# Windows of a filter loaded from a position-major grid in memory instead of cut by transposes on TensorE

**Trace summary.** How to read it: one execution, slowest core, us unless ns; L and a number is a source line. 1 busy time by engine, 2 the same in 40 slices (tenths; PEclk the granted TensorE clock), 3 DMA queues, 4 the chain that set the end, 5 groups by cost and what they waited for, 6 DMA issues and landing times.

```text
span 548.6 us, 7809 instructions; the slowest of 8 cores (540.7 to 548.6 us)
## 1 busy us (share of the span) xinstructions
PE 502.3 (92%) x2963; PEld 438.8 (80%) x2963; DVE 331.4 (60%) x738; ACT 229.2 (42%) x398; POOL 150.5 (27%) x254
## 2 busy tenths in 40 slices
PE   0399979888999999999999999888999999999996
PEld 0255979877588888898999999877588888999996
DVE  5662567894531278987654658894631367665564
ACT  0421523473330025675655533473430035765563
POOL 8310164665251001202060044664260001200000
PEclk9989989999999999999998999999999999999998
DMA  8640821000101113000321100000100000010102
GB/s 207 200 162 16 231 103 74 1 0 23 41 18 32 50 39 116 2 24 16 108 100 54 39 1 0 2 1 23 43 17 5 1 1 1 1 39 0 40 1 78
DMA packets 16790, 26.18 MB, mean 48 GB/s; under 512 B 5229, under 2 KB 6013, under 8 KB 16753
## 3 DMA queue, kind: packets, MB, share of 16 engines
q1 hardware_dynamic: 11553, 17.20, 10.2%
q10 hardware_dynamic: 5200, 8.48, 4.9%
HBM read 19.10 MB, written 4.90 MB: 44 GB/s over the span
## 4 chain that ended last, share of the span: by engine, by line
PE 70%; DVE 15%; DMA 5%; POOL 5%; ACT 2%; issue 2%; SPq 0%; ACTq 0%; DVEq 0%; POOLq 0%
PE psum L1573 63%; PE psum L1863 6%; DMA reg_a<-in_w2T 3%; DVE reg_f_r L415 1%; DVE reg_y L1129 1%; POOL reg_y L678 1%; DVE reg_a_r L1373 1%; DVE reg_a L1312 1%; DVE reg_f_r L1453 1%; DVE reg_m_r L1373 1%; DMA reg_m<-agent_scratch 1%; ACT reg_a L809 1%; POOL reg_m L662 1%; POOL reg_m L661 1%; DVE reg_y L1296 1%
## 5 line engine op out<-in xcount | busy, mean ns | idle before, releaser
L1453 DVE TENSOR_TENSOR reg_f_r<-psum,reg_f_r 117x512 fp32r<-117x512 f32 x90 | 61.9, 689 | 64.0 <-ACT reg_f_r L809 63.8
L809 ACT ACTIVATE reg_f_r<-psum 117x512 fp32r<-117x512 f32 x90 | 53.7, 598 | 58.8 <-PE psum L1863 58.1
L1573 PEld LDWEIGHTS psum<-op_dn,reg_y 128*128 128x128 f32 x512 | 67.6, 193 | 6.2 <-DVE reg_y L1487 0.7
L1573 PE MATMUL psum<-reg_a_r,reg_f_r 128*128 128x392 f32 x264 | 65.5, 348 | 4.2 <-DVE reg_a_r L1373 2.8
L1573 PE MATMUL psum<-op_dn,reg_y 128*128 128x117 f32 (+5 forms) x512 | 67.2, 274 | 0.0
L1573 PE MATMUL psum<-reg_f_r,op_up 119*128 119x512 f32 x192 | 60.7, 424 | 0.8 <-DVE reg_f_r L1453 0.8
L1007 ACT ACTIVATE reg_y<-psum 128x512 f32<-128x512 f32 x90 | 53.8, 597 | 17.4 <-PE psum L1573 10.3
L1863 PE MATMUL psum<-ident,reg_a 128*117 128x128 f32 x360 | 56.3, 280 | 0.2
L1573 PEld LDWEIGHTS psum<-reg_a_r,reg_f_r 128*128 128x128 f32 x264 | 48.8, 192 | 5.6 <-issue 4.4
L1863 PEld LDWEIGHTS psum<-ident,reg_a 128*117 128x117 f32 x360 | 45.9, 183 | 1.6 <-DVE x L1468 1.0
L991 ACT ACTIVATE reg_a<-x,small 128x416 f32<-128x416 f32 (+2 forms) x24 | 15.1, 669 | 69.0 <-DVE small L1122 69.0
(11 more groups left out here) (207 smaller groups left out, 994.7 us busy)
## 6 DMA issues: line engine op xcount, KB each, us to landing
xin<-in_x SPq DMA_DIRECT2D x8, 512.0 KB, 3.6
reg_a<-in_x_turned SPq DMA_DIRECT2D x4, 1024.0 KB, 7.7
out<-x SPq DMA_DIRECT2D x16, 256.0 KB
reg_a<-in_proj ACTq DMA_DIRECT2D x1, 1024.0 KB, 9.1
reg_a<-in_w1T ACTq DMA_DIRECT2D x1, 1024.0 KB, 12.2
reg_y<-in_pwT ACTq DMA_DIRECT2D x1, 1024.0 KB, 10.3
w_k<-in_wk ACTq DMA_DIRECT2D x1, 1024.0 KB, 5.4
w_q<-in_wq ACTq DMA_DIRECT2D x1, 1024.0 KB, 7.9
```

Of the source, the lines that this page charges most:

```text
L809: return act.activation(out_, in_, ACT.Copy, scale=scale)
L1453: dve.tensor_tensor(win_lo[0:WIN_N, s % 2, :], psum[0:WIN_N, 4 + s % 2, :], win_hi[0:WIN_N, s % 2, :].bitcast(F32), ALU.subtract).then_inc ...
L1573: return pe.matmul(out_, lhsT, rhs, start=start, stop=stop, **kw)
```

**Starting point.**

| | us |
|---|---|
| median of 3 runs | 549.85 (549.67 to 550.47) |
| the profiled execution | 550.89 |
| its span on the slowest core | 548.6 |
| TensorE busy | 502.3 (92%) |
| VectorE busy | 331.4 (60%) |
| ScalarE busy | 229.2 (42%) |
| GpSimd busy | 150.5 (27%) |

**Task.**

```python
x = x + _L0_conv_ref(_gn(x), ...)                    # first layer
...
y = _upfirdn2d_sep(x, up_filter, UP, 1, PADDING, float(UP * UP))      # x is _gn(x); 12 taps along each side
y = y + bias[None, :, None, None]
y = jnp.where(y >= 0, y, y * SLOPE) * GAIN
y = jnp.clip(y, -CLAMP, CLAMP)
y = _upfirdn2d_sep(y, down_filter, 1, DOWN, (0, 0, 0, 0), 1.0)
...
x = x + y                                            # second layer
```

**Modification.** The transposes of the steps are gone. For each pair of channel tiles the normalised image (`x2n`, unpadded) is turned once, in four blocks of eight rows, by TensorE; ScalarE copies a block to SBUF, and SyncE stores it to a grid in memory, in which a cell holds the 256 channels of one position (1 KB) and whose borders are zeroed once at the start. Each step then loads its two windows from the grid into one of seven buffers: SyncE issues the first and, in one step of three, the second; ScalarE issues the second in the others. In those two steps of three VectorE also makes the high part, in the third ScalarE does; the low part is subtracted from the buffer in SBUF. The second image's pooled rows move from VectorE to GpSimd, and several of its stages to other steps and PSUM banks.

```diff
+GRID, GRID_TOP, GRID_LEFT = 48, 7, 9
+CELL = 2 * P
+BLOCK_ROWS = 8
+BLOCKS = H // BLOCK_ROWS
...
+RAW = 7
...
+def on_act(s):
+
+    return s % 3 != 2
...
+        def load_window(eng, b, s, j):
+
+            g = STEPS * b + s
+            pair, patch = UNITS[2 * s + j]
+            for q in range(blocks_of(patch) + 1):
+                eng.wait_ge(block_stored[q], 32 * (2 * b + pair + 1))
...
+            eng.dma_start(raw[0:rows * cols_, g % RAW, CELL * j:CELL * j + CELL],
+                          bass.AP(tensor=grid_dram.tensor, offset=cell(pair, k0, l0), ap=steps + [[1, CELL]]))\
+                .then_inc(raw_load[g % RAW], 16)
...
+            def store_block(b, pair, q):
+
+                sp.wait_ge(turn_ready, 2 * BLOCKS * b + BLOCKS * pair + q + 1)
+                for k in range(2):
+                    sp.dma_start(bass.AP(tensor=grid_dram.tensor, offset=cell(pair, BLOCK_ROWS * q, W // 2 * k),
+                                         ap=[[GRID * CELL, W // 2], [CELL, BLOCK_ROWS], [1, CELL]]),
+                                 turned[:, q, CELL * k:CELL * k + CELL]).then_inc(block_stored[q], 16)
+
+            def load_windows(b, s):
+
+                ring_free(sp, b, s)
+                load_window(sp, b, s, 0)
+                if not on_act(s):
+                    load_window(sp, b, s, 1)
...
+                for s in range(RAW):
+                    load_windows(b, s)
                 if ahead:
-                    mix_bounce(b + 1)
-                store(b, 0, 1)
+                    load_x(b + 1, (2, 3))
+                for s in range(RAW, STEPS):
+                    load_windows(b, s)
...
                 def win_copy(s):
 
-                    act.wait_ge(win_made, STEPS * b + s + 1)
-                    copy(win_hi[0:WIN_N, s % 2, :], psum[0:WIN_N, 4 + s % 2, :]).then_inc(win_high, 1)
+                    g = STEPS * b + s
+                    if on_act(s):
+                        return
+                    act.wait_ge(raw_load[g % RAW], 16 * raw_loads(g))
+                    if s >= 2:
+                        act.wait_ge(up_made, g - 1)
+                    copy(win_hi[0:WIN_N, s % 2, :], raw[0:WIN_N, g % RAW, :]).then_inc(win_high, 1)
...
                 def win_rest(s):
 
-                    dve.wait_ge(win_high, STEPS * b + s + 1)
-                    dve.tensor_tensor(win_lo[0:WIN_N, s % 2, :], psum[0:WIN_N, 4 + s % 2, :],
+                    g = STEPS * b + s
+                    if on_act(s):
+                        dve.wait_ge(raw_load[g % RAW], 16 * raw_loads(g))
+                        if s >= 2:
+                            dve.wait_ge(up_made, g - 1)
+                        link(dve.tensor_copy(win_hi[0:WIN_N, s % 2, :], raw[0:WIN_N, g % RAW, :]))
+                    else:
+                        dve.wait_ge(win_high, act_copies(g))
+                    dve.tensor_tensor(win_lo[0:WIN_N, s % 2, :], raw[0:WIN_N, (STEPS * b + s) % RAW, :],
                                       win_hi[0:WIN_N, s % 2, :].bitcast(F32), ALU.subtract).then_inc(win_low, 1)
...
+                def turn_x2(pair, q):
...
+                    for k in range(2):
+                        for c in range(2):
+                            at = BLOCK_ROWS * W * q + P * k
+                            ins = pe.transpose(psum[:, 4 + q % 2, CELL * k + P * c:CELL * k + P * c + P], x2n[:, c, at:at + P], ident[:])
+                    ins.then_inc(turn_made, 1)
...
-                def cut(s):
-
-                    if s >= 2:
-                        pe.wait_ge(win_low, STEPS * b + s - 1)
-                    for j in range(2):
...
-                        for c in range(2):
-                            at = P * (2 * j + c)
-                            ins = pe.transpose(psum[0:WIN_N, 4 + s % 2, at:at + P],
-                                               xpad_run[:, 2 * pair + c, start:start + WIN_N], ident[:])
-                    ins.then_inc(win_made, 1)
...
-                    if s + 2 < STEPS:
-                        cut(s + 2)
+                    if TURN1_AT <= s < TURN1_AT + BLOCKS:
+                        turn_x2(1, s - TURN1_AT)
                     if s + 1 < STEPS:
                         up(s + 1)
```

More of the change, by code:

```diff
@@ L84, in window, with cell, blocks_of @@
     return m - EDGE, n - EDGE, rows, cols
+def cell(pair, row, col):
+    return ((pair * GRID + col + GRID_LEFT) * GRID + row + GRID_TOP) * CELL
+def blocks_of(patch):
+    return (min(H, window(*patch)[0] + window(*patch)[2]) - 1) // BLOCK_ROWS
 def section(patch):
@@ L120, with raw_loads, act_copies @@
 RING = 4
-LAST_BN_AT, STAT1_AT, NORM1_AT, PAD1_AT = 1, 2, 3, 9
+RAW = 7
+LAST_BN_AT, STAT1_AT, NORM1_AT, X2N_AT, TURN1_AT = 1, 2, 3, 9, 10
+TURN0_AT = {(5, 3): (0, 1), (6, 1): (2, 3)}
+STORE1_AT = (19, 20, 22, 23)
+def on_act(s):
+    return s % 3 != 2
+def raw_loads(g):
+    return 2 * (g // RAW + 1)
+def act_copies(g):
+    return sum(not on_act(k % STEPS) for k in range(g + 1))
+PW_LOAD_AT, XT_LOAD_AT, OUT_AT, MIX_OUT_AT = RAW + 2, (26, 31), (27, 36), 32
 RSQRT_PARTS = 12
 NORM_PARTS, NORM_GAPS = RSQRT_PARTS + 4, 3
[L126 to L129, removed]
+ROWS_AT, BN_AT = (4, 5, 6, 7, 14, 17, 18), (9, 10, 13, 14)
+STAT_AT, NORM_AT, XN_AT = 15, 16, (26, 28, 30, 32)
+COLS_AT = {17: (0, 1), 18: (2, 3), 19: (4, 5), 20: (6,)}
+POOLED_AT, MIX_AT, CONV_AT, PW_AT, TURN_AT = 22, 24, 28, 36, 43
+NEXT_ROWS_AT = {4: (0, 1, 2, 3), 10: (4, 5, 6)}
 TAP_STEPS = 5
+ZEROS, MATRICES, STRIPS, PICKS = range(1, 5)
+PAR_TURNED, TAPS_SPREAD, B1_MADE, DOWN_TURNED = range(1, 5)
 TAPS_AROUND = (0, 1, 2, 3, 5, 6, 7, 8)
@@ L444, in agent_back, with ring_free, load_x @@
             eng.dma_start(at_in[AG * hh:AG * hh + AG, :, HD * hh:HD * hh + HD], src).then_inc(at_loaded, 16)
+        def ring_free(eng, b, s):
+            g = STEPS * b + s
+            if g >= RAW:
+                eng.wait_ge(win_low, g - RAW + 1)
+        def load_window(eng, b, s, j):
[3 more added lines that the diff above has]
+                eng.wait_ge(block_stored[q], 32 * (2 * b + pair + 1))
+            if s < RAW and b == 0:
+                eng.wait_ge(border_zeroed, 16 * 8)
+            k0, l0, rows, cols_ = window(*patch)
+            down, right = [CELL, rows], [GRID * CELL, cols_]
+            steps = [down, right] if patch[0] == RIGHT else [right, down]
+            eng.dma_start(raw[0:rows * cols_, g % RAW, CELL * j:CELL * j + CELL],
+                          bass.AP(tensor=grid_dram.tensor, offset=cell(pair, k0, l0), ap=steps + [[1, CELL]]))\
+                .then_inc(raw_load[g % RAW], 16)
         @block.sync
         def _(sp):
-            def load_x(i):
-                for t in range(CT):
+            def load_x(i, ts=range(CT)):
+                for t in ts:
                     if i:
@@ L474, in agent_bounce, with clear_borders, border @@
                     agent_back(sp, i, hh)
+            def clear_borders():
+                for pair in range(2):
+                    for row, rows in ((-GRID_TOP, GRID_TOP), (H, GRID - GRID_TOP - H)):
+                        sp.dma_start(bass.AP(tensor=grid_dram.tensor, offset=cell(pair, row, -GRID_LEFT),
+                                             ap=[[GRID * CELL, GRID], [CELL, rows], [1, CELL]]),
+                                     border(GRID, rows)).then_inc(border_zeroed, 16)
+                    for col, n in ((-GRID_LEFT, GRID_LEFT), (W, GRID - GRID_LEFT - W)):
+                        sp.dma_start(bass.AP(tensor=grid_dram.tensor, offset=cell(pair, 0, col),
+                                             ap=[[CELL, H], [GRID * CELL, n], [1, CELL]]),
+                                     border(H, n)).then_inc(border_zeroed, 16)
+            def border(rows, n):
+                zero = agg[0:rows].rearrange("p t a -> p (t a)")[:, 0:CELL]
+                return zero.rearrange("p (o c) -> p o c", o=1).broadcast_to([rows, n, CELL])
+            def store_block(b, pair, q):
[9 more added lines that the diff above has]
+                    load_window(sp, b, s, 1)
             def store(b, pair, half):
@@ L623, in _ @@
                                          base=-WIN_N - pair, pattern=[[0, PT_N]], channel_multiplier=1)
[L624 to L631, removed]
+            ins.then_inc(pool_setup, 1)
+            for kind, (outer, inner, of_outer) in enumerate(((WW, WH, False), (WW, WH, True), (SH, SW, True), (SH, SW, False))):
+                n = outer if of_outer else inner
+                pick = tap_pick[kind].rearrange("p (a b) -> p a b", a=outer)
+                one = ident[0:n, 0:n].rearrange("p (a b) -> p a b", **({"b": 1} if of_outer else {"a": 1}))
+                ins = pool.tensor_copy(pick, one.broadcast_to([n, outer, inner]))
+            ins.then_inc(pool_setup, 1)
             def agent_pooled(i):
@@ L779, in image @@
                         .then_inc(h1_low, 1)
[L782 to L785, removed]
                 for s in range(STEPS):
[L787 to L792, removed]
+                    if s == X2N_AT:
```

(64 more changed lines are left out.)

222 lines of the change are left out of this document (104 added, 118 removed).

**Outcome.** The kernel now needs 2.8% more time.

With the change the kernel takes 565.87 us (median of 4 runs, 563.45 to 569.15), beside 550.16 us for the kernel before on the same chip: a ratio of 1.0284 (95% interval 1.0240 to 1.0329). It is slower by about 16 us, where 532 us had been forecast. Medians in this document are of all executions of a kernel, and ratios leave out those in which one die ran behind the other at a lower granted clock.

A forecast was written before the change was run, and what follows sets the result against it. TensorE was taken to bound the kernel where the change acts, with VectorE close. Gains of 10 us in the second image and 7 in the first took 550 to 533 us, stated as 532, range 516 to 548.

The forecast's parts named there:

- 10 in the second image: Second image's 45 steps: 0.33 us saved in each, 15 us, less 3.5 for turns and 1 for first loads.
- 7 in the first: First image's steps at about 1.80 us each: 10 us saved, less 3.5 for block turns.
- the cuts: Four transposes at each step's start on TensorE: 0.43 us of 2.03, 39 us over 90 steps, all taken away.
- the floor of a step: TensorE's step without its four transposes: 1.60 us instead of 2.03, not expected to be reached everywhere.
- The DMA's throughput isn't the bound of the steps: Window loads, 234 packets of 1 KB a step at 77 ns, fill 1.1 us of every engine, hidden behind 1.6.
- The rival that had been named: Window loads bound the steps: packets at twice 77 ns, 2.3 us a step, about 580 us; slower had chance 0.17.
- a step at full clock in all 90: TensorE's steps in both images were priced from profiled durations: about 1.70 us in the second, 1.80 in the first.
- 1 us for the first loads: Beginning of the second image's steps: 1 us taken off that image's 15 us gain for its first window loads.
- 1.80 us a step in the first image: First image's steps: VectorE about 1.5 us plus 0.28 for copies, row sums leaving for GpSimd; 10 us gained before turns.

**Why the prediction was wrong.**

The forecast was 532 us, from 550 by a gain of 17 (10 in the second image, 7 in the first); measured were 565.87, beside 550.16 before.

**The main cause.** Taking the cuts off TensorE left it waiting. The windows now come over memory and VectorE, and TensorE waits for them at each image's beginning (2.31, 1.08 and 1.25 us ahead of the second image's first three up filters) and again and again in the first image. Behind those waits the clock is granted at half: about 58 us of the middle core against about 5 before (from mean granted clocks of 0.948 and 0.996), some 10 us of the difference in the start and the rest in the two images. A step that takes 1.6 us at full clock then takes about 3.1. And VectorE, which now copies the windows, sets many steps of the first image itself. Three runs on the chip show it. With nothing but idle transposes put into the waits ahead of an image's first three up filters, the time fell from 1.0284 to 1.0142 of before; with VectorE copying an eighth of the high part, to 1.0106; with both, to 1.0038 (1.0012 to 1.0064). So the feed of TensorE, by VectorE's added work, by the waits and by what they do to the clock, accounts for nearly all of the loss against the kernel before; the forecast gain on top of that none of these runs reached. Both runs with the smaller copy leave work out, so they show what the copies cost, not a kernel to use.

The Trainium skill says of this (TensorE: Matmul & The Clock Gate, Part 1: The HAM clock gate) that the array has two clock states, 1.2 and 2.4 GHz, that the throttled one is the default, and that activity releases it. The traces here agree on the two levels: the halved stretches show 0.50, the others 1.00, and an up filter's three weight loads take 0.97 us in the one and 0.53 in the other.

**What was right.** The price of the cuts and the floor of a step: at full clock steps of 1.59 us are seen, where 1.60 was forecast, and ten steps of the second image at full clock take 1.71 us each, where 1.70 was. The DMA's throughput isn't the bound of the steps, as forecast: half clock is seen at a DMA share of 0.37 and full clock at 0.73, and VectorE waits for window loads two or three times a core, mostly at the two beginnings. The rival that had been named, small packets at twice the 77 ns read before, so that loads bound every step and the time is 580 us, had the direction right but not the mechanism: by the share of SyncE's queue a packet took 61 ns (0.229 x 16 x 566.9 us over 34143 packets).

**Step that failed first: a step at full clock in all 90.** The 10 us forecast for the second image were taken from durations at full clock. On the slowest core 20.5 us of those steps (474.2 to 487.9 and 498.1 to 505.0) run at half clock, where a step takes 3.1 us or more; at 1.71 they would have taken about 11 us, so about 9 us went there, an estimate from these rows. With 3.6 us more of waiting at the beginning than was allowed for (next point), 207.0 - 10 + 9 + 3.6 gives 209.6 us for the second image on that core; it takes 209.4. The cores bear the price out: four with 20.5 us at half clock take about 4 us longer than four with 10.2 us (208.3 to 209.4 against 204.5 to 205.1). By that price 20.5 us at half clock cost about 8 us rather than 9, so the sum comes nearer than its terms are known. In the middle core the second image takes 206.7 us: the gain is gone there too.

**Mis-sized: 1 us for the first loads, set against the second image's gain.** A block is turned, copied, stored, and loaded again. On SyncE the first load of the second image stands behind eight stores that take 7.21 us to issue, and VectorE waits 4.40 us for the window; TensorE's waits sum to 4.64 us. The first image has the same 4.3 us of waiting on VectorE.

**Mis-sized: 1.80 us a step in the first image.** At full clock 15 steps of it take 2.20 us each, or 2.04 where no block is turned among them, and VectorE is busy 4.93 of 5 us. The estimate added the copies at 0.28 us a step and let the row sums leave for GpSimd for nothing. Beside GpSimd some copies take 0.69 us instead of 0.42 and some low parts 0.83 or more instead of 0.69. So a part of the relief was spent again on the same engine. Instead of 7 us gained, the first image lost 10.3 (254.7 us against 244.4). The clock is a good half of what was lost: with idle transposes in the waits ahead of the first three up filters, two cores kept full clock through the whole first image and took 248.5 and 248.6 us for it, 6 less than the middle core with the change alone, 4 more than before and 11 more than forecast. With the copies cut to an eighth of their columns and the row sums from 31 additions to 7 as well, two cores at full clock took 240.8 and 242.4. So the copies and the row sums account for about 7 of those 11 us. With idle transposes in all the steps of the first image the clock held too, but the image took 254.4 us; TensorE then had about as much to do as with the cuts, so this gives no price for the clock.

**Left out: the start.** Nothing was set down for zeroing the grid's borders. The start takes 97.8 us instead of 91.6 in the middle core, and 13.7 us of it run at half clock instead of 3.4. The kernel before had two cores with 10 to 14 us of half clock there, and their starts took 95.2 and 96.5 us, so most of the loss goes with the clock. With the border stores moved behind the first loads the kernel took 564.11 us, which can't be told from 565.87; why the clock falls more often in the start stays open.

**Not in the sum: eight cores.** A forecast for one core was taken for the slowest of eight. In the profiled executions the slowest is 7.9 us behind the middle core, where before it was 5.4. With an eighth of the copies' columns, 7 of the 31 additions of row sums and the first waits filled, two cores that kept a mean clock of 0.995 took 534 us, near the forecast, while the slowest, at 0.968, took 553.0 in the same execution, and the median was 551.81. That core had one wait of 2.26 us on TensorE, for a late window, and fell to half clock behind it; in its first image it spent 23.9 us at half clock, the two others none.

**Open.** With the smaller copy and the filled waits the first image still takes 7.7 us more than before in the middle core. Leaving out 24 of the 31 additions of row sums as well took back 5.7 of them; how this divides between GpSimd's work, the issue of loads on ScalarE, waits for late windows and the clock wasn't separated. An earlier issue of each image's first loads, ahead of the rest of the stores, wasn't tried.

**What to carry to other kernels.**

When work is taken off a busy engine, price the feed that takes its place before the work saved: the round trip at each beginning, and what the neighbours' instructions take while they run beside each other. On TensorE a wait can cost twice, once as the wait and again as the halved clock that the traces show behind it, so a floor worked out at full clock holds only where the engine stays fed. With eight cores look at the slowest one's clock: here, with some of the work left out, two cores came near the forecast and the time was still that of the one that had waited.

**What the runs showed of the hardware.**

- Beside GpSimd instructions on SBUF, some of VectorE's instructions that read SBUF take longer: a copy of 117 x 512 took 0.69 us instead of 0.42, an operation on 128 x 2 took 0.41 instead of 0.16, and one subtraction took 1.62 instead of 0.69. Others don't: beside the same two GpSimd operations as the 1.62 us, the next clamp took its usual 0.41 and the next subtraction 0.68. Before, where the subtraction read one input from PSUM, it stayed at 0.67 to 0.69 us beside GpSimd's scaling of `x`. The Trainium skill (SBUF — State Buffer, Who interferes with whom) says that a VectorE instruction with two SBUF inputs contends with a GpSimd instruction that reads SBUF, for a shared port pair. The subtraction of 1.62 us agrees with that, and so do those before the change; the copy has one input, and in which mode it runs no row tells.
- Issuing one window load of 117 KB (117 rows of 1 KB) held ScalarE's queue for 0.80 us and SyncE's for 0.78 to 0.90, while a load of 512 KB took 0.49 us to issue (two in 0.98). In these transfers the issue time goes with their form and not with their bytes.
- On the slowest core TensorE's clock fell to half in the second image behind waits of 2.31, 1.08 and 1.25 us with short matmul groups between them. With idle transposes in these waits it stayed at 1.00 there on six cores of eight.
